# A graph-attention edge loop: the steps of four engines written out, with constants for registers

**Trace summary.** One profiled execution on the slowest core, in us unless ns is written; L12 is line 12 of the kernel. 1 busy time (PEld: TensorE's weight loads), 2 busy tenths in 40 slices (PEclk: granted clock), 3 DMA queues, 4 the chain that ended last, 5 costly groups with the idle time before them and its releaser, 6 DMA issues. The chain is left out here.

```text
span 3062.2 us, 43618 instructions
## 1 busy us (share of the span) xinstructions
PE 2338.9 (76%) x9082; PEld 1586.6 (52%) x9082; DVE 2264.8 (74%) x3546; ACT 964.5 (31%) x3042; POOL 1905.5 (62%) x2040
## 2 busy tenths in 40 slices
PE   0848888877888788778888888888785653779997
PEld 0625555545555555445555555555453331768886
DVE  7968898888888888888888989888875562612224
ACT  2713333333333333233333333333331210523332
POOL 2947777777777777777777777777774543362000
PEclk9959888889888888898898888888987776589998
DMA  8446666656666666566666666566679872210000
GB/s 255 172 114 174 169 173 169 171 157 188 175 175 169 172 168 170 163 184 172 171 176 170 171 166 173 158 195 170 176 154 112 114 104 62 57 32 14 17 21 32
DMA packets 323293, 439.15 MB, mean 143 GB/s; under 512 B 115532, under 2 KB 258558, under 8 KB 322930
## 3 DMA queue, kind: packets, MB, share of 16 engines
q0 software_dynamic: 90000, 262.14, 35.5%
q1 hardware_dynamic: 232338, 175.80, 19.6%
q10 hardware_dynamic: 848, 0.26, 0.0%
HBM read 351.33 MB, written 86.62 MB: 143 GB/s over the span
## 5 line engine op out<-in xcount | busy, mean ns | idle before, releaser
L996 POOL DMA_INDIRECT src_in<-t_node_rows,rec_in x1760 | 1681.8, 956 | 670.7 <-issue 505.8
L1059 PE MATMUL p_sum<-weighted,hot 128*128 128x264 f32 x3520 | 1099.3, 466 | 209.0 <-DVE weighted L1250 209.0
L1059 PEld LDWEIGHTS p_sum<-weighted,hot 128*128 128x128 f32 x3520 | 775.7, 227 | 489.5 <-issue 184.9
L1200 DVE SCALAR_TENSOR_TENSOR prod<-p_enc,near 128x512 f32<-128x512 f32 x880 | 561.9, 679 | 160.7 <-ACT near L1122 155.3
L1250 DVE TENSOR_TENSOR weighted<-src_in,p_turn 128x1024 f32<-128x1024 f32 x440 | 533.6, 1213 | 77.5 <-PE p_turn L1049 66.5
L1204 DVE TENSOR_REDUCE dots<-prod 128x32 f32<-128x1024 f32 x440 | 536.8, 1220 | 15.2
L1106 ACT ACTIVATE hot<-apart 128x128 f32<-128x128 f32 x440 | 136.1, 309 | 921.8 <-PE p_sum L1059 921.4
L1038 PE MATMUL p_pick<-win,hotT 128*128 128x272 f32 x880 | 344.0, 475 | 38.1 <-DMA win<-t_node_rows 37.5
L1122 ACT COPY near<-p_pick 128x272 f32<-128x272 f32 x440 | 169.9, 386 | 512.3 <-PE p_pick L1038 506.5
L1033 PE MATMUL p_enc<-expander,attrT 30*128 30x256 bf16 x1760 | 291.9, 288 | 0.8 <-DMA attrT<-t_block_attr 0.8
L1024 PE MATMUL p_pick<-ident,hot 128*128 128x128 f32 x440 | 152.0, 346 | 180.8 <-ACT hot L1106 180.3
(11 more groups left out here) (334 smaller groups left out, 1673.6 us busy)
## 6 DMA issues: line engine op xcount, KB each, us to landing
win<-t_node_rows SPq DMA_DIRECT2D x440, 136.0 KB
t_block_sums<-sums SPq DMA_DIRECT2D x110, 528.0 KB
src_in<-t_node_rows,rec_in POOLq DMA_INDIRECT x1760, 2.8
attrT<-t_block_attr SPq DMA_DIRECT2D x330, 36.0 KB
flags_in<-t_block_flags SPq DMA_DIRECT2D x440, 4.0 KB
t_node_rows<-out_rows SPq DMA_DIRECT2D x49, 136.0 KB, 1.7
x<-in_x SPq DMA_DIRECT2D x4, 1536.0 KB, 26.2
out_x<-x SPq DMA_DIRECT2D x48, 128.0 KB
```

Of the source, the lines that this page charges most:

```text
L996: pool.indirect_dma_start(src[:, q.par, b, k, :], None, scr["rows"], bass.IndirectOffsetOnAxis(ap=rec_i[:, q.par, b, k:k + 1], axis=0)).th ...
L1059: last = nc.tensor.matmul(p_sum[b % 2][:, 0:ROW], hot[:, q.par, b, :], weighted[:, b, k, :], start=(k == 0), stop=(k == W - 1))
L1200: nc.vector.scalar_tensor_tensor(prod[:, b % 2, 2 * half:2 * half + 2, :], p_enc[(PAIRS * b + half) % len(p_enc)][:, :, :], 0.0, near[:, q ...
```

**Starting point.**

| what | value |
|---|---|
| time, median of 3 runs | 3065.85 us (3065.67 to 3067.48) |
| the profiled execution: time / span | 3064.0 us / 3062.2 us |
| busy share of the span: TensorE / VectorE / GpSimd / ScalarE | 76% / 74% / 62% / 31% |
| gathers of the edge loop (line 996): count, first and last start | 1760, at 184.5 and 2502.4 us |
| one gather, min / median / max | 940 / 946 / 2188 ns |
| gathers, busy in all / idle before them in all | 1681.8 us / 670.7 us |
| instruction queue: packets, bytes | 98, 0.80 MB |

**Task.**

```python
h = (x @ W.T).reshape(n, H, D)
h_src, h_dst = h[src], h[dst]
alpha = einsum('ehd,hd->eh', h_src, a_src) + einsum('ehd,hd->eh', h_dst, a_dst)
enc = relu(edge_attr @ edge_W.T + edge_b).reshape(-1, H, D)
alpha = alpha + sum(enc * h_dst, axis=-1)
alpha = where(alpha >= 0, alpha, 0.2 * alpha)
ex = exp(alpha - segment_max(alpha, dst)[dst])
attn = ex / maximum(segment_sum(ex, dst)[dst], 1e-10)
out = segment_sum(h_src * attn[..., None], dst).reshape(n, H * D) + bias
```

**Change tried.** The steps of the loop are issued as straight code for SyncE, GpSimd, TensorE and ScalarE: every step number, and with it every semaphore count and buffer address, is a Python integer. The operations, their order on each engine, their buffers and their semaphores stay. (SyncE still reads the first node of a window from a table into a register.) The semaphore `table_stored` no longer gets the start value 1, and the first of its waits, for zero, is left out.

```diff
-        def loop(engine, body, last):
-
-            for k in range(RING):
+        def steps(body, last):
+
+
+            for k in range(STEPS - 2):
                 body(straight(k))
-            turns = (STEPS - RING - 2) // RING
-            with engine.Fori(0, turns) as i:
-                for u in range(RING):
-                    body(Step(i * RING + RING + u).of(i + 1, u))
             last()
...
-        def grouped(i, u):
-            return Step(i * turn + RING + u).of(i * (turn // RING) + 1 + u // RING, u % RING)
...
             for k in range(RING):
                 load(straight(k))
-
-            nc.sync.sem_inc(s["table_stored"], 1)
             for k in range(RING):
                 body(straight(k))
-            with nc.sync.Fori(0, GROUPS - 1) as i:
+            for i in range(GROUPS - 1):
                 for u in range(turn):
                     if u == LOADED_AT:
-                        sp.wait_ge(s["table_stored"], i * 48 + 49)
-                    body(grouped(i, u))
+                        sp.wait_ge(s["table_stored"], 48 * (i + 1))
+                    body(straight(RING + i * turn + u))
...
-            loop(nc.gpsimd, gather, last)
+            steps(gather, last)
...
-            loop(nc.tensor, body, last)
+            steps(body, last)
...
-            loop(nc.scalar, body, last)
+            steps(body, last)
...
                 elif k == 2 * WAY_BITS:
-                    dve.wait_ge(s["table_stored"], i * 48 + 1)
+                    if i:
+                        dve.wait_ge(s["table_stored"], 48 * i)
```

**Estimate beforehand.** The prediction took GpSimd's gathers to bound the edge loop, with time lost only where GpSimd waits for VectorE. From 3066 us it took 10 us for faster TensorE and ScalarE answers, giving 3056 us, 3036 to 3070 in 8 of 10 cases.

**Effect.** Run time stayed within half a per cent, up by 0.37%.

The changed kernel is slower: 3081.5 us (median of 28 runs, 3071.5 to 3100.4) beside 3072.0 us for the kernel before on the same chips, ratio 1.0037 with a 95% interval of 1.0026 to 1.0048. The ratio is that of the means, 3083.2 and 3071.8 us, which lie 11 us apart (the medians lie 9 us apart). So the 34 us between the two spans overstate the difference: the traces are used here for where time goes, and the size of the change comes from the timed runs.

The account below looks back on a forecast made before the run.

Parts of the forecast that it names:

- GpSimd's gathers bound the loop: Edge loop: each gather takes 0.95 us, the next starts 0.30 us later, also in straight code; sixteen take 20.0 us a step.
- engines that answer sooner wait longer: Engines other than GpSimd: saved issue time is mostly off the path, since VectorE waits for gathered rows to land.
- Answers in constants are quicker: TensorE and ScalarE: without register and jump work (66.9 us idle in 800 at TensorE's weight loads), faster answers return 10 us.
- GpSimd's lost time can be had back: GpSimd's waits for VectorE, 184.5 to 2240 us: 33 us lost, of which about a third, 10 us, comes back.
- VectorE's extra work: Stretches where most of GpSimd's lost time was placed, as where 59 gathers ran in place of 64.
- The rival, fetching straight code: Five engines' instruction fetches through busy DMA engines: half a microsecond lost in 110 steps, 55 us, 3121 us; slower 0.13.
- The last steps: End of the loop: 40 gathers per 80 us, DMA engines 95% busy, bound by transfers, nothing to gain.

**Why the prediction was wrong.**

It forecast 3056 us, 10 us faster than before; the kernel became 11 us slower (ratio 1.0037, 3081.5 us), outside the range of 3036 to 3070. Of the 25 us between 3056 and 3081.5, 6 us are the kernel before itself: the forecast started from 3066 us, three runs, and before measured 3072.0 us in the runs beside the change.

**The main cause.** One instruction answers later with constants, and it stands on the chain that GpSimd waits for; nothing else was shown to cost time. ScalarE's one-hot build (the matrix that TensorE picks and adds rows with) waits for TensorE's sum, which reads the buffer it overwrites. With constants it answers that sum about 98 ns after its end, where it answered after 44. It waits for two things, and with constants the wait for the sum, which comes last, became an instruction of its own ahead of the build. (The Trainium skill's page "Perfetto Trace Analysis" says under "Identifying Dependency Chains" that an instruction which waits on several engines may get separate semaphore instructions ahead of it; the trace agrees, and puts about 98 beside 44 ns on it here.) Three results give its size. In the kernel before, with all loops kept, a later start of this build alone, by about 90 ns, gave a ratio of 1.0031 (1.0015 to 1.0048); by that dose 54 ns are 0.19%, an estimate. With only ScalarE's steps written out the ratio was 1.0022 (1.0005 to 1.0039), and with the two waits exchanged in it, so that the build answers after 37 ns, 0.9994 (0.9981 to 1.0008). With the waits exchanged in the whole change the ratio was 1.0016 in place of 1.0037, not measured side by side. So the late answer carries about half of the loss; the intervals are wide.

**What stays open.** The changed kernel with the waits exchanged still measured 1.0016 (1.0000 to 1.0032). The rest may be chance or may have a cause of its own. The idle time that quicker answers gather at the start of TensorE's step (273 us of 1900 there, 197 before) is a weak candidate: with ScalarE's steps alone written out and the waits exchanged it was 262 us, and nothing was lost. No run separates this.

**GpSimd's gathers bound the loop: half right.** A gather took 946 ns and the next one started 0.30 us later in the loop and in straight code alike, as forecast, and GpSimd's and SyncE's steps alone written out gave 0.9987 (0.9970 to 1.0004). But "engines that answer sooner wait longer", mostly off the path, missed how close the other chain runs: from VectorE's weighting over TensorE's sum, ScalarE's one-hot build, TensorE's picks and ScalarE's move back to VectorE. Sixteen gathers take 20.0 us; the 40 steps from 300 to 2200 us in which VectorE also writes `kept_planes` for the tables of the next group took 20.30 us in the median before, 20.34 after and 20.42 with the late build alone (from one row maximum to the next). Whatever this chain loses beyond its slack GpSimd loses for good.

**Answers in constants are quicker: the step that failed.** The prediction took TensorE's weight loads' idle time (66.9 us in 800) for register work, and gave back a third of GpSimd's lost time, 10 us, for quicker answers of TensorE and ScalarE. That idle time was the wait for VectorE, taken by a register instruction: with the part that stood under VectorE's name already it was 120.4 us, and after the change 125.6 us stand there. TensorE's answers did get quicker (95 to 55 ns), and its steps alone written out gave 1.0004 (0.9988 to 1.0019): no gain that can be measured. Of ScalarE's answers the moved rows got quicker too (123 to 37 ns), which gave nothing that can be measured either; the one-hot build, which stands on the chain again and again, got slower.

**GpSimd's lost time can be had back: right, by another means.** The prediction counted 33 us lost before the last steps, as the idle time beyond 0.30 us before each gather, and saw most of it in VectorE's extra work. The usual idle time is 0.305 us, and by that its own sum comes to 25 us. One trace of each kernel showed 25 us (before) and 52 us (changed) from 300 to 2200 us; these two executions lie further apart than the kernels do. Four products that nothing uses, put into TensorE's idle time at the step's start, took that to about 2 us, and the time to 0.9891 (0.9863 to 0.9919) in the kernel before and 0.9906 (0.9877 to 0.9935) in the changed one. The clock granted to TensorE, which the prediction did not price, was the cause of it: it rose from 0.88 to 0.94 in the changed kernel. A sum takes 3.88 us at 1.2 GHz and 1.94 to 2.05 us at 2.4 GHz, and at the lower level it makes VectorE late.

**The rival, fetching straight code: wrong way to a right sign.** The prediction gave it 55 us and GpSimd as its victim. Instruction packets did rise from 0.95 to 2.07 MB over two queues (the table of before names only the larger, 0.80 MB), but these queues took 0.1% each, the gather's pace did not change, and TensorE's part, which brings 0.90 MB of the 1.12 MB, cost nothing measurable.

The last steps, which run at 40 to 44 gathers per 80 us with the DMA engines 95% busy, stayed as they were, as forecast.

**What to carry to other kernels.**

Before constants replace registers, look at which of an instruction's waits comes last, and see that it is the one the instruction itself carries; the first wait in the program's order stayed on the instruction here, and the later ones went ahead of it as instructions of their own. An "issue" gap before an instruction that waits is no proof of register work: see first whether a register instruction ahead of it holds the wait. Where one engine paces a loop with no slack, price the chain that feeds its buffers at TensorE's lower clock too; filling TensorE's idle time was worth 1% here, nearly three times what the change cost.

**What the runs showed of the hardware that was not expected.**

A wait that stands on a separate instruction ahead of ScalarE's activation made it start about 98 ns after the event, a wait on the activation itself 37 ns after it. The same sum of four products took 3.88 us in a stretch whose granted clock was 0.57 on average and 1.94 us right behind it, where the clock was 1.00. Four 128x128 products a step that nothing reads, 1.05 us together at 2.4 GHz and 1.92 us at 1.2 GHz, took 34 us off the kernel before (3038.3 beside 3072.0 us).
